# Transposes of the gathered list moved ahead of the weighted sum in a sparse attention kernel

### Which function is being tuned?

```
lQ = masked_x @ Wlq ; lK = x @ Wlk ; lV = x @ Wlv + blv          # N = 4096 rows, D = 256
local_scores = lQ @ lK.T / 16, where adj, else -1e9             # adj: about 0.05% ones and the diagonal
global_scores = (masked_x @ Wgq) @ (mean(x) @ Wgk).T / 16 ; es = masked_x @ Wes
le, ge, ee = exp(each - row maximum) ; denom = sum(le) + ge + ee
res = le/denom @ lV + ge/denom * (mean(x) @ Wgv + bgv) + ee/denom * (masked_x @ Wev + bev)
out = layernorm(x + maximum(res, masked_x))
```

### What was edited?

In every step the block that transposes the gathered rows of tile n+2 goes from behind the weighted sum of tile n to directly behind the list's scores, ahead of the transposes of the masked rows. On ScalarE the two copies that empty those transposes go from behind the normalisation to directly behind `unlisted`, ahead of `masked_transposed`, Square, the exponential and the normalisation. No instruction is added or removed, and no wait changes its condition.

```diff
 # ScalarE, step n
                 if tile(n + 3) and n + 3 >= 3:
                     unlisted(n + 3)
+                if tile(n + 2):
+                    t = n + 2
+                    for h in range(H):
+                        act.wait_ge(s("xlp"), 2 * t + h + 1)
+                        if t >= 2 and h == 0:
+                            act.wait_ge(s("Sp"), t - 1)
+                        a_.copy(xTl[t % 2][:, h, :], bank[h][:, 0:LISTED]).then_inc(s("xl"), 1)
                 if tile(n + 3) and n + 3 >= 3:
                     masked_transposed(n + 3)
...
                     a_.activation(o_t[t % 2][:, :], y[t % 2][:, :], ACT.Identity, ...).then_inc(s("norm"), 1)
-                if tile(n + 2):
-                    (the same copies)
 # TensorE, step n
                     last.then_inc(s("Sp"), 1)
 
+                if tile(n + 2):
+                    t, r = n + 2, (n + 2) % RINGS
+                    (wait for the gather of tile t)
+                    for h in range(H):
+                        if t:
+                            pe.wait_ge(s("xl"), 2 * t + h - 1)
+                        for c in range(LC):
+                            ...
+                            last = t_.transpose(bank[h][:, c * P:(c + 1) * P], rows_in, ident[:, :])
+                        last.then_inc(s("xlp"), 1)
+
                 if tile(n + 3) and n + 3 >= 3:
                     masked_transposed(n + 3)
...
                     (the weighted sum of tile n)
                     last.then_inc(s("Op"), 1)
 
-                if tile(n + 2):
-                    (the same transposes)
```

More of the change, by code:

```diff
@@ L880, in _ @@
                     last.then_inc(s("Sp"), 1)
+                if tile(n + 2):
+                    t, r = n + 2, (n + 2) % RINGS
+                    if t < SPLIT:
+                        pe.wait_ge(s(f"gathx{t}"), 16 * LC)
+                    else:
+                        pe.wait_ge(s(f"gath{r}"), 16 * LC * (t // RINGS) + 16 * LC)
+                    for h in range(H):
+                        if t:
+                            pe.wait_ge(s("xl"), 2 * t + h - 1)
+                        for c in range(LC):
+                            rows_in = vals01[:, r, c, h * P:(h + 1) * P] if c < 2 else vals2[:, r, h * P:(h + 1) * P]
+                            last = t_.transpose(bank[h][:, c * P:(c + 1) * P], rows_in, ident[:, :])
+                        last.then_inc(s("xlp"), 1)
                 if tile(n + 3) and n + 3 >= 3:
```

### Where does the old version spend its time?

The page is one execution under the profiler, slowest core; times in us unless marked ns, Lnnn a source line. Parts: engine busy times, 40 slices in busy tenths (PEclk is TensorE's granted clock), DMA queues, the critical chain, the costliest instruction groups (busy, mean ns, idle before and its releaser), DMA issues. The chain is left out here.

```text
span 304.2 us, 5712 instructions
## 1 busy us (share of the span) xinstructions
PE 271.3 (89%) x1628; PEld 232.4 (76%) x1628; DVE 195.4 (64%) x704; ACT 172.6 (57%) x481; POOL 161.8 (53%) x214
## 2 busy tenths in 40 slices
PE   2947999989997999799999999999999999999950
PEld 2836898768785888587788877788888888888830
DVE  0599536800999699558898678799885433444373
ACT  2505462444647654655767566666766767767631
POOL 6000000847787554768776488875665666565110
PEclk9995999996999999799999999999999999999995
DMA  7999999969269742985895348875644565544000
GB/s 248 388 397 348 357 364 389 361 215 331 79 175 325 284 142 77 309 292 145 277 312 166 110 136 245 287 216 170 185 146 140 152 177 180 167 127 134 25 18 34
DMA packets 44468, 65.65 MB, mean 216 GB/s; under 512 B 8851, under 2 KB 35222, under 8 KB 44438
## 3 DMA queue, kind: packets, MB, share of 16 engines
q1 hardware_dynamic: 31104, 38.28, 37.8%
q0 software_dynamic: 6800, 20.98, 22.9%
q10 hardware_dynamic: 6534, 6.03, 6.0%
HBM read 56.89 MB, written 12.58 MB: 228 GB/s over the span
## 5 line engine op out<-in xcount | busy, mean ns | idle before, releaser
L328 POOL DMA_INDIRECT vals<-table,idx_all x87 | 94.6, 1088 | 41.7 <-issue 28.1
L653 DVE CUSTOM_DVE_ANT_0 SE<-bank,bias 128x448 f32<-128x448 f32 x32 | 20.0, 624 | 55.7 <-PE bank L879 53.9
L900 PE MATMUL bank<-vals,PT 128*128 128x256 f32 x192 | 47.7, 385 | 0.0
L879 PE MATMUL bank<-xTl,TT 128*128 128x320 f32 x128 | 40.4, 438 | 5.0 <-ACT xTl L511 5.0
L900 PEld LDWEIGHTS bank<-vals,PT 128*128 128x128 f32 x192 | 37.4, 195 | 5.3
L503 ACT ACTIVATE o_t<-y,shift,rstd 128x256 f32<-128x256 f32 x32 | 19.2, 599 | 35.5 <-POOL shift L341 31.0
L349 POOL DMA_INDIRECT vals<-in_x,idx_all x9 | 11.0, 1221 | 49.4 <-issue 49.4
L763 PE MATMUL bank<-wlv,xT_all 128*128 128x256 f32 x128 | 31.6, 403 | 5.2 <-ACT held L395 5.2
L787 PE MATMUL bank<-mT,A 128*128 128x128 f32 x256 | 35.0, 281 | 1.1 <-ACT mT L409 1.1
L925 PE MATMUL bank<-wevx,mT 128*128 128x259 f32 x128 | 34.2, 390 | 0.0
L787 PEld LDWEIGHTS bank<-mT,A 128*128 128x128 f32 x256 | 31.9, 196 | 1.7 <-ACT mT L409 1.7
(11 more groups left out here) (136 smaller groups left out, 509.2 us busy)
## 6 DMA issues: line engine op xcount, KB each, us to landing
adj_area<-in_adj SPq DMA_DIRECT2D x14, 1024.0 KB, 8.3
m_row<-in_L_gnn_masked_x SPq DMA_DIRECT2D x32, 128.0 KB, 4.7
table<-held ACTq DMA_DIRECT2D x16, 256.0 KB
table<-in_x SPq DMA_DIRECT2D x4, 1024.0 KB, 16.6
x_own<-in_x SPq DMA_DIRECT2D x32, 128.0 KB, 3.8
out_rows<-o_t SPq DMA_DIRECT2D x32, 128.0 KB, 1.7
held<-in_x SPq DMA_DIRECT2D x2, 1024.0 KB, 10.2
vals<-in_adj SPq DMA_DIRECT2D x2, 1024.0 KB, 15.6
```

Of the source, the lines that this page charges most:

```text
L328: g_.indirect_dma_start(out=into, out_offset=None, in_=table, in_offset=bass.IndirectOffsetOnAxis(ap=idx_all[0:FILL[c], t, c:c + 1], axis= ...
L653: v_.tensor_tensor_reduce(out=Et[:, 0:KEYS], in0=bank[2][:, 0:KEYS], in1=bias[t % 3][:, 0:KEYS], scale=1.0, scalar=3.0e38, op0=ALU.add, op ...
L879: last = t_.matmul(bank[2][:, P:KEYS], TT[t % 3][:, h * P:(h + 1) * P], xTl[t % 2][:, h, :], start=(h == 0), stop=(h == H - 1))
L900: last = t_.matmul(bank[4][:, 0:D], PT[n % 2][:, c + 1, :], v, start=False, stop=(c == LC - 1))
```

### How fast was the old version?

| what | before |
|---|---|
| median of 3 runs | 304.84 us (304.66 to 305.42) |
| profiled execution: own time, and span | 306.07 us, 304.2 us |
| mean granted TensorE clock | 0.959 |
| PE busy | 271.3 us, 89% |
| DVE busy | 195.4 us, 64% |
| ACT busy | 172.6 us, 57% |
| POOL busy | 161.8 us, 53% |
| L900, the weighted sum's matmuls on gathered values | 47.7 us in 192, six a step |
| main loop's first step | about 77.7 us into the span |

### What did the forecast say?

TensorE, without idle time in most steps, was taken as the bound, so only its waits and clock could change. 304.84 + 4.6 - 4.5 = 304.9 us, tipped up to 305.2 by slightly later gathers; range 302.0 to 307.5.

### Did it help?

Change in run time: +1.4%.

The changed kernel takes 309.98 us (307.28 to 313.09) where the kernel before takes 304.75 (302.82 to 305.42). The ratio is 1.0141 (95% interval 1.0084 to 1.0197): slower, clear of the noise though by less than 2%, and above the forecast range. By the medians the loss is 4.9 us (309.64 - 304.75), by the ratio 4.3 (0.0141 x 304.75).

A forecast was written before the change was run, and what follows sets the result against it.

The forecast's parts named there:

- Steps with no wait are unmoved: In most steps TensorE has no idle time, so moving its work inside a step is worth nothing there.
- The waits for ScalarE's copies and for the accumulator go away: After 105 us, five TensorE waits for ScalarE's copies, 4.0 us in all, and two for the accumulator, 1.0, go away.
- The first gathers cost more: Early steps: a new gather wait of 1.7 us; loop 2.6 us late by its third step, 4.6 with a lowered clock.
- Perhaps 4.5 of these 6.9 us come back: Of 4.0 copy waits, 1.0 accumulator waits and 1.9 clock loss, 4.5 us return; the rest becomes waits for late-issued gathers.
- The strongest way to the other side: Late start becomes slack for later gathers, clock holds, all 6.9 us return against 2.6, giving 300.5; chance of faster 0.34.

### Why was the prediction wrong?

The measured outcome is a loss of 4.9 us by medians (309.64, without the one run at 313.09, against 304.75) and 4.3 by the ratio (1.0141, 1.0084 to 1.0197). Its main cause is that the list's transposes stand earlier in TensorE's fixed order and reach the gathered rows before these have landed: TensorE's waits for gathers grew from 0.9 to 11.2 us in the profiled executions. With the same new order, but transposes that read resident rows and wait for no gather, the kernel took 298.65 us, 11.0 less than the changed kernel by medians and 9.7 by the ratios to the kernel before. The same replacement in the old order left 304.04 us, where that order took 304.47.

The forecast was 305.2 us, in a range of 302.0 to 307.5. Point by point:

- **Steps with no wait are unmoved.** Right. The undisturbed late steps last 6.34 us in both orders.
- **The waits for ScalarE's copies and for the accumulator go away.** Right as to the waits: 5.0 us became 0.4, and 1.4 became none. The idea that this order is the better one where the gather plays no part was also borne out, by 5.4 us, the distance of the two kernels with resident rows.
- **The first gathers cost more.** A new wait of 1.7 us in step 1 was forecast, though the times it was taken from, 88.1 and 86.2, are 1.9 apart; it was 2.33. A lowered clock behind it was forecast as a chance; it came, at a mean grant of 0.66 over 5 us, and the step grew by 3.63 (steps are counted from 0). The next gather landed at the same moment as before (97.36 against 97.32), so step 2 gave 1.19 back. The lateness up to step 3 was 2.6 in the forecast without the clock, 4.6 with it; the loop measured 2.4, clock and all. This term was, if anything, too large.
- **"Perhaps 4.5 of these 6.9 us come back" is the step that failed.** It took the later gathers as something that would only trim the gain. From step 3 on the loop did not get 4.5 us shorter: it got 1.6 longer (4.01 - 2.43). The gathers after step 3 cost 7.9 us of waits (3.98 + 1.80 + 1.59 + 0.49), more than all that the new order had won there. The forecast had set 2.4 us (6.9 - 4.5) aside for them. What it missed is this. In step 6 the first tile of a new group was wanted near 125.6 us, and its gather, which could be issued only when VectorE had finished the list, let TensorE go at 129.58. That wait of 3.98 took the place of the 1.91 us for the copies, and the lowered clock that was to be saved came behind it again. In steps 8 and 9 the loop did win 1.56 us, and then paid 2.01 in step 10. GpSimd had not kept up: it made the last issue for the tile that this step waits for 3.8 us before step 10 began in the old order (152.26 - 148.45), and 2.4 before it in the new (154.69 - 152.24), where it then took 6.4 us until the rows let TensorE go.
- **The strongest way to the other side** was that the early lateness would turn into slack for later gathers. It did not. The lateness also made VectorE and GpSimd late: VectorE's decode of a list stands behind its work on scores, and the gather of a tile waits for a weighted sum four tiles back, for which GpSimd stood idle 1.86 us before its issue at 93.49 in the changed kernel. The last instruction on the list that tile 8 needs moved from 116.29 to 118.58 us, and the first issue for tile 8 from 117.37 to 119.66.

How the loss divides between the two halves: with only TensorE's half of the change the kernel took 311.45 us, with 7.9 us of gather waits and 4.7 of waits for copies. So the copies ahead of Square and exponential do no harm of their own that shows; whether they help there is not shown either, as the two intervals overlap (1.0177 to 1.0315 and 1.0084 to 1.0197). Moving only the copies, to just ahead of the normalisation, with the transposes left late, took 302.63 us (ratio 0.9961, 0.9924 to 0.9998). The waits for copies vanished, and of their 5.0 us only 1.2 to 1.8 were won: waits for gathers grew from 0.9 to 3.0 us, those for the accumulator from 1.4 to 2.5, and in the profiled execution the lowered clock was gone from step 6 but came in step 16, behind a wait of 2.20.

Two statements of the Trainium skill bear on this. Its page "PSUM — Partial Sum Buffer", section "Engine vs sequencer instructions", says that matmuls start and complete in program order. By that rule nothing behind a waiting transpose can fill its wait; the trace agrees, as the weighted sum of step 6, whose last input ScalarE had copied by 126.79 us (126.21 + 0.58), began only at 131.08, behind the transposes at 129.58. Its page "TensorE: Matmul & The Clock Gate", Part 1, gives the two levels of 1.2 and 2.4 GHz, the lower one for an idle engine; the grants of 0.66 and 0.62 behind the long waits agree. The rows for the first of the two, from the changed kernel:

```profile
126.21 0.58 ACT L472 COPY PT<-bank 128x512 f32<-128x512 f32 x1
131.08 1.06 PE L911 MATMUL bank<-held,PT 128*128 128x256 f32 x2
```

How the 10 to 11 us divide between waiting and clock can only be estimated. An undisturbed step lasts 6.33 us, so the lowered clock took about 1.9 us in step 1 (10.57 - 6.33 - 2.33) and as much in step 6 (12.21 - 6.33 - 3.98). In the profiled execution of the new order with resident rows the grant was 1.00 throughout the loop, and the loop was 11.8 us shorter than in the changed kernel (217.08 - 205.24). The old order gives 1.7 for the clock in one step (10.19 - 8.52, step 6 with the same wait of 1.91, without and with the full clock in the kernel before and in its version with resident rows). So some 3.4 to 3.8 of the 11.8 are clock and the other 8 are waiting: the 11.2 us of gather waits, less the waits for the accumulator and others that came in. Against the kernel before, which had the lowered clock in step 6 as well, only the one in step 1 is new. Nothing was run that held the clock fixed.

### What carries over to other kernels?

On an engine that works strictly in order, moving an operation ahead in a step also moves ahead the moment at which its input is wanted. Before doing so, measure for every step, not only the first, how long after the last issue the old order came to the data, and take the shift off that distance. The steps to look at first are those whose issue hangs on another engine, and those in which large loads share the DMA engines. Here that distance was 8.9 and 7.7 us in steps 6 and 10, the new order left 3.2 and 4.6, and the rows needed 7.2 and 6.4. A wait removed in a loop that several engines pace is worth what the next limit leaves: here less than 2 us of 5.0.

### What did the runs show of the hardware?

A wait of about 2 us may or may not be followed by a lowered clock. The kernel before waited 1.91 us for ScalarE's copies in step 6 and then ran 124.4 to 129 us at a mean grant of 0.63. The same kernel with resident rows had the same wait of 1.91 us in the same step and kept the full clock, and the step was 8.52 us long rather than 10.19. The rows of that stretch, in the kernel before and in the one with resident rows:

```profile
124.40:129.00 4.60, 4.55 (x13) 3.61 (x14) 1.51 (x7) 3.47 (x11) 3.35 (x6) 0.63 0.98 296
123.00:128.40 5.40, 5.40 (x32) 4.68 (x33) 2.96 (x12) 4.06 (x13) 4.31 (x7) 1.00 0.86 272
```

Nor did the longer wait always bring it: with TensorE's half of the change alone, a wait of 1.75 us for a gather was followed by a lowered clock (0.84 on average over 101.8 to 112.3 us, and a step of 10.43 us where the same step took 6.78 in every other kernel), and one of 1.81 us for the copies, three steps later, was not (1.00 over 127.2 to 137.3).

An estimate that adds the clock's loss to every such wait, or to none, is therefore off by up to 1.7 us a wait in this kernel (10.19 - 8.52).

In the changed kernel the gathered rows of tile 8 released TensorE 7.2 us after the last issue, while the DMA engines were busy 92% of the time (0.92 in the row 123.48 to 129.50 above). The median landing of these gathers in the kernel before was 4.1 us, the longest 8.3. A median over the whole kernel says little of the stretch with the large loads.
